# A two-layer decoder kernel: planes cleared from SBUF, shorter rounds, later sums on GpSimd, spare matmuls on TensorE

## The chip, the cores and the metric

The kernel runs on one core of one Trainium2 chip. The metric is the device time of one execution in microseconds (us). The engines are named as in the profile: PE is TensorE's matmul, PEld its weight load, DVE is VectorE, ACT is ScalarE, POOL is GpSimd, SP is SyncE, which issues most DMAs (SPq in the rows is its queue).

## What is computed

Two decoder layers act on x, 4 sequences of 512 tokens with 128 features. Each layer has self-attention (16 heads of 8), cross-attention to a context of 77 tokens, and a feed-forward part with 8 experts and one shared expert. Every part is residual and takes a layer norm of x first. What matters here:

```
x = x + L0_attn(layernorm(x));  x = x + L0_xattn(ctx, ctx, layernorm(x), mask)
# L0 ffn: experts choose tokens, over all scores together
scores = softmax(xf @ gate_weight.T).T;  vals, idx = top_k(scores.reshape(-1), S * 2)
gate = zeros((E, S)).at[idx // S, idx % S].add(vals)
out = einsum('es,esd->sd', gate, expert_outputs) + shared(xf)
x = x + L1_attn(layernorm(x));  x = x + L1_xattn(layernorm(x), ctx)
x = x + L1_ffn(layernorm(x))    # top 2 experts per token, a shared expert
```

In layer 0 a token may be chosen by any number of experts, so its expert rows are added up in memory; in layer 1 each token has exactly two.

## The kernel before, in words

One Python function, `plan()`, writes a single list of steps. `build()` walks this list once for each engine, and each engine emits its own part of every step, so the order of the list is the order in each engine's queue. The stages are SELF0, CROSS0, FFN0, SELF1, CROSS1 and FFN1.

An attention stage is a `stream`: 16 groups n (4 batches of 4 groups of 4 heads), each of 16 score tiles. For a score tile PE makes `max` (L1388), DVE takes its negative maximum (L1789), step `mT` puts the maxima of a group into the stationary operand (ACT's copy to `qm`, L1113), PE makes the score `sc` (L1418), ACT its exponential (L1190), and PE the product `pv` (L1442). 22 `max` steps lead the first `sc`. Side work hangs at positions between them: for batch b the norm (`ln`, `ln2`, `xT`), the projections q, k (`proj`) and v. In SELF0 the norms of batches 1 to 3 lie inside the stream; in SELF1 they lie with the head (L368), one item after every two, together with `sum` of those batches. A projection's high and low halves (ACT `ch`, POOL `cl`, L1043) go to DRAM `planes` by three SP DMAs (L881) and come back as `ks` and `qs` stacks (L901), two groups ahead. ACT's next `proj` waits until POOL made the `cl` before it. POOL also runs `prepare(n)` at fixed `mT` steps: it loads an expert's weights, splits them and stores them.

`sums` are three DRAM arrays of 2176 rows of 128 floats, into which FFN0's expert rows are added by indirect DMA. SP clears them at the start with three DMAs from one DRAM row of zeros, broadcast to all rows (L864 to L866), before the first `planes` store.

FFN0 picks its threshold in 15 rounds, two bits in each: `bit` (DVE compares all scores with three candidates and counts, L1869 to L1871), `bsum` (PE adds over partitions, L1647), `passed` (DVE reads the sum and sets the bits, L1879 to L1883), and then one matmul step of the shared expert (`up` or `down`), whose result DVE adds to x (L2114) ahead of the next `bit`. After the rounds come `choose`, four `place` steps and the first four `list` steps, each a DVE part and a small PE part in turn. Then 39 tiles run: POOL gathers a tile's rows (L1013) 12 tiles ahead, PE does `rup` and `rdown`, and POOL adds the rows to `sums` (L1097) or, in FFN1, stores them to `routed` (L1100). After FFN0, SP loads `sums` back, and DVE adds three parts for each batch to x (`sum`, L2081).

Of the kernel before, what the change touches and what calls it, by code (L numbers as in the profile page):

```python
# [93 lines left out]
def plan():  # L94
# [115 lines left out]
    def self_attention(ph, following=()):  # L210
        def prep(b):

            return (list(zip((1, 4, 5), norm(ph, b))) if ph == SELF0 else []) + [(3, x) for x in self_project(ph, b)]
# [68 lines left out]
    def ffn(ph, before):  # L282
# [27 lines left out]
        if ph == FFN0:  # L310
            side += cross1_context()
            for k in BITS:
                put("bit", k)
                put("bsum", k, h=1)
                put("passed", k)
                for x in shared[:1]:
                    put(*x)
                shared = shared[1:]
            put("choose", h=1)
            for x in ("a", "b", "c", "d"):  # L320
                put("place" + x, h=1)
            lists = [("list", c) for c in range(CHUNKS)]
            for x in lists[:AHEAD // CHUNK]:
                put(*x, h=1)
            lists = lists[AHEAD // CHUNK:]
# [42 lines left out]
    later = [x for b in range(1, B) for x in [(("sum", b), 0)] + norm(SELF1, b)]  # L368
    run(merge(self_head(SELF1) + self1_lead, later, 2))
# [9 lines left out]
def build(nc, a):  # L379
# [61 lines left out]
    with ExitStack() as ctx:  # L441
# [103 lines left out]
        def hidl(unit):  # L545
# [48 lines left out]
                (wf[:, 0:2 * S], wf[:, 2 * S:4 * S], on_words[:, 4 * S:6 * S], on_words[:, 6 * S:8 * S])]  # L594
        back0 = [part.rearrange("p (k t d) -> p k t d", k=NSUM, t=QT) for part in
# [138 lines left out]
        def summed(eng, ph, b):  # L734

            if ph == SELF1:
                eng.wait_ge(sem("sums_added"), b + 1)
# [78 lines left out]
        def _(sp):  # L816
# [47 lines left out]
            for k in range(NSUM):  # L864
                zero_row = a["zq"][0, 0:2 * D].bitcast(F32).partition_broadcast(NT * P + P)
                sp.dma_start(sums[k], zero_row).then_inc(sem("sums_cleared"), 16)  # L866
            issued = {"q": 0, "k": 0}
            for kind, args, hb in steps:
# [66 lines left out]
                if key == ("mT", SELF0, 2):  # L935
                    load_pack(2)
            for i in range(TILES - NY, TILES):
# [17 lines left out]
        def _(pool):  # L955
# [54 lines left out]
            def gather(ph, i):  # L1010
                to, rows, n = gather_slot(ph, i), (tokens0, tokens1)[LAYER[ph]], (ROW0, D)[LAYER[ph]]
                pool.wait_ge(sem("slots_known"), i // CHUNK + 1 if ph == FFN0 else CHUNKS + 1)
# [9 lines left out]
            for kind, args, hb in steps:  # L1022
# [22 lines left out]
                if key == ("proj", SELF0, 0, "k"):  # L1045
# [8 lines left out]
                           .then_inc(sem("v_ones"), 1)  # L1054
                        eng.memset(mnegb[:], 0.0).then_inc(sem("mneg_cleared"), 1)
# [22 lines left out]
                if key in (("list", AHEAD // CHUNK - 1), ("inverse",)):  # L1078
# [3 lines left out]
                    if ph == FFN0:  # L1082
                        pool.wait_ge(sem("gates_stored"), 16)
                        pool.wait_ge(sem("sums_cleared"), 16 * NSUM)
                    for i in range(AHEAD):
                        gather(ph, i)
                if kind == "rdown":
# [3 lines left out]
                    pool.wait_ge(sem("targets_known"), i // CHUNK + 1 if ph == FFN0 else CHUNKS + 1)  # L1091
# [1155 lines left out]
```

## Time and profile before

| | us |
|---|---|
| median of 3 runs | 1273.44 (1270.54 to 1276.26) |
| the profiled execution | 1262.87 |
| its span, first to last instruction | 1260.7 |
| PE busy | 907.1 (72%) |
| DVE busy | 760.3 (60%) |
| ACT busy | 624.9 (50%) |
| POOL busy | 397.7 (32%) |
| mean granted TensorE clock | 0.832 of full speed |

The profiled execution is 10.6 us shorter than the median of the timed runs. Busy shares are means over stages with different limits, so they are read stage by stage: by the chain of work that ended last, by the time line of a stretch, and by the waits. The granted clock of TensorE has two levels here, 0.50 and 1.00 of full speed (1.2 and 2.4 GHz); a number between them is a stretch with both.

### The profile page before, as it was taken

How to read it: one execution, taken by the hardware profiler on the slowest of the kernel's cores; microseconds unless marked ns; L12 is line 12 of the kernel's file. 1: busy time of each engine (PE TensorE's matmuls, PEld its weight loads, DVE VectorE, ACT ScalarE, POOL GpSimd, SP SyncE). 2: the span in 40 equal slices, each digit the busy share in tenths (PEclk: the TensorE clock that was granted, in tenths of full speed). 3: DMA queues.
4: the chain of work that ended last, by engine and by line, in shares of the span. 5: the costliest groups of instructions: out<-in, count | busy, mean ns of one | idle time of the engine just before them, and what ended most of it. 6: DMA issues, size and time to landing. Idle time of an engine off the chain costs nothing.

```text
span 1260.7 us, 23236 instructions
## 1 busy us (share of the span) xinstructions
PE 907.1 (72%) x7440; PEld 490.3 (39%) x7440; DVE 760.3 (60%) x1991; ACT 624.9 (50%) x1174; POOL 397.7 (32%) x442
## 2 busy tenths in 40 slices
PE   2003888898888897557878158989887889839973
PEld 0000222222224554346767012222222667628873
DVE  2003787978634455557763387877983665496544
ACT  1000576667576566103666117867776444425641
POOL 5000102504503333105888305321432000007773
PEclk7555798889799999557998558989998999868987
DMA  6764021212112220005988502311211000015886
GB/s 162 37 36 74 9 89 43 69 41 94 34 31 82 87 72 18 1 2 165 242 211 196 135 17 81 93 34 47 93 51 34 1 10 10 9 59 163 272 247 187
DMA packets 85944, 105.23 MB, mean 83 GB/s; under 512 B 12070, under 2 KB 58695, under 8 KB 85636
## 3 DMA queue, kind: packets, MB, share of 16 engines
q1 hardware_dynamic: 70388, 75.45, 23.0%
q0 software_dynamic: 15440, 28.29, 8.9%
q8 instruction: 65, 1.06, 0.4%
q14 instruction: 51, 0.42, 0.1%
HBM read 79.13 MB, written 28.44 MB: 85 GB/s over the span
## 4 chain that ended last, share of the span: by engine, by line
PE 40%; DVE 15%; issue 9%; DMA 5%; ACT 4%; POOL 4%; SPq 1%; POOLq 0%; DVEq 0%; ACTq 0%
PE pv L1442 6%; PE mx L1388 4%; DVE mneg L1789 3%; PE small L1418 2%; PE small L1316 2%; PE small L1318 2%; PE small L1317 2%; PE mx L1316 2%; PE mx L1318 1%; PE mx L1317 1%; DMA sums<-rope,target 1%; DVE xn L1747 1%; PE small L1477 1%; PE small L1629 1%; PE small L1449 1%
## 5 line engine op out<-in xcount | busy, mean ns | idle before, releaser
L1789 DVE TENSOR_REDUCE mneg<-mx 128x1 f16<-128x512 f32 x512 | 321.8, 686 | 164.3 <-PE mx L1388 162.0
L1190 ACT ACTIVATE pt<-small 128x512 f32<-128x512 f32 (+1 forms) x608 | 330.7, 598 | 177.4 <-PE small L1418 101.8
L1388 PE MATMUL mx<-ks,qs 32*128 32x512 f16 x512 | 137.6, 422 | 153.5 <-DMA qs<-planes 107.3
L1388 PEld LDWEIGHTS mx<-ks,qs 32*128 32x128 f16 x512 | 32.1, 92 | 333.7 <-issue 222.3
L1442 PE MATMUL pv<-pt,va 128*32 128x512 f32 x1024 | 151.4, 666 | 3.2 <-ACT pt L1190 3.0
L1028 POOL TENSOR_TENSOR rstd<-veps,minus_half 128x4 f32<-128x4 f32 x24 | 25.0, 1043 | 406.8 <-DVE veps L1735 406.8
L1418 PE MATMUL small<-qm,ks 32*128 32x512 f16 x512 | 127.2, 403 | 7.2 <-ACT pt L1190 7.1
L1013 POOL DMA_INDIRECT on<-tokens,source x78 | 79.4, 1018 | 94.3 <-issue 59.5
L1043 POOL TENSOR_TENSOR cl<-cf,ch 128x512 f16<-128x512 f32 (+1 forms) x21 | 23.9, 1136 | 172.3 <-ACT ch L1113 172.3
L1629 PE MATMUL small<-of_expert,b1r 128*128 128x128 f16 x312 | 72.4, 232 | 2.6 <-issue 1.3
L1113 ACT ACTIVATE qm<-small 128x512 f16<-128x512 f32 x32 | 19.7, 617 | 108.9 <-PE small L1400 108.9
L1266 ACT ACTIVATE va<-small 128x512 f32<-128x512 f32 x78 | 46.5, 596 | 53.6 <-PE small L1318 52.2
L1097 POOL DMA_INDIRECT sums<-rope,target x39 | 63.0, 1614 | 15.8 <-issue 10.0
L2067 DVE TENSOR_TENSOR va<-va 128x512 f16<-128x512 f32 x78 | 52.8, 686 | 8.7 <-ACT va L1113 8.7
L1784 DVE TENSOR_REDUCE mnegb<-mx 128x4 bf16<-128x308 f32 x64 | 29.7, 480 | 43.8 <-PE mx L1382 43.8
L1113 ACT ACTIVATE ch<-small 128x256 f16<-128x256 f32 (+1 forms) x40 | 14.9, 373 | 79.7 <-PE small L1614 79.5
L1318 PE MATMUL small<-ch,ks 128*128 128x128 f16 x208 | 48.8, 235 | 0.0
L1316 PE MATMUL small<-ch,ks 128*128 128x128 f16 x208 | 48.8, 235 | 0.0
L1317 PE MATMUL small<-cl,ks 128*128 128x128 f16 x208 | 48.8, 235 | 0.0
L1113 ACT ACTIVATE va<-va 128x512 f16<-128x512 f32 x78 | 48.3, 622 | 0.0
L1100 POOL DMA_INDIRECT routed<-rope,target x39 | 41.0, 1050 | 14.6 <-issue 8.5
L1418 PEld LDWEIGHTS small<-qm,ks 32*128 32x128 f16 x512 | 33.5, 94 | 30.4 <-issue 19.9
(354 smaller groups left out, 2286.4 us busy)
## 6 DMA issues: line engine op xcount, KB each, us to landing
ks<-halves SPq DMA_DIRECT2D x52, 256.0 KB
qs<-halves SPq DMA_DIRECT2D x52, 256.0 KB
w1f<-halves SPq DMA_DIRECT2D x26, 256.0 KB
w2f<-halves SPq DMA_DIRECT2D x26, 256.0 KB, 3.5
qs<-planes SPq DMA_DIRECT2D x48, 128.0 KB, 2.2
planes<-ch SPq DMA_DIRECT2D x40, 128.0 KB, 2.3
w1f<-in_w POOLq DMA_DIRECT2D x18, 256.0 KB, 3.0
w2f<-in_w POOLq DMA_DIRECT2D x18, 256.0 KB, 3.1
```

Source lines behind the costliest of these rows:

```text
L1013: eng.indirect_dma_start(gathered[:, to, 0:n], None, rows[:, :], bass.IndirectOffsetOnAxis(ap=source[:, i:i + 1], axis=0))\
L1097: eng.indirect_dma_start(sums[i % NSUM][:, :], at_row, ry[:, k % NY, :], None, compute_op=ALU.add)\
L1113: return eng.activation(out, in_, ACT.Copy)
L1190: eng.activation(pt[0:rows, t % NPT, :], small[0:rows, score_bank[u], :], ACT.Exp, scale=scale)\
L1316: mm(out, lh, rh, start=start, stop=False)
L1317: mm(out, lh, rl, start=False, stop=False)
L1318: return mm(out, ll, rh, start=False, stop=stop)
L1388: mm(mx[:, u % NMX, :], qs[r, slot_of[ph, n], tile(qt)], ks[r, ks_slot[ph, n], :], start=True, stop=True)\
L1418: mm(small[:, score_bank[u], :], ks[r, ks_slot[ph, n], tile(kt)], qm[r, n % 2, :], start=True, stop=True)\
L1442: last = mm(out, vals, pt[:, t, :], start=kt == 0, stop=kt == QT - 1)
L1629: mm(out, b1r[:, tile(ft)], of_expert[:, i:i + 1].to_broadcast([P, P]), start=True, stop=False)
L1789: eng.tensor_reduce(mneg[:, n % 2, qt, r:r + 1], mx[:, u % NMX, :], AX.X, ALU.max, negate=True)\
```

## The change

The broadcast clears at the start are gone. GpSimd sets 128 x 2048 floats of SBUF to zero (`zeros`, a part of `on` that is not yet used). SP copies them into each array of `sums` by two DMAs, after steps `mT` 8, 10 and 13 of SELF0.

In FFN0's rounds the shared expert's step stands ahead of `bsum`, four spare matmuls (`warm`, of 512 columns each, into `pv`, which nobody reads then) follow `bsum`, and the candidates of the next round are made in `passed` by one instruction straight from `inc` and the old `thr`. There are also 9 spare matmuls behind `choose`, 4 behind each `place` and 8 behind each of the first four lists.

The sums and norms of batches 1 to 3 leave SELF1's head and go into its stream. The three adds of such a sum are made by GpSimd, not VectorE; the sum of batch 0 stays.

GpSimd's gathers and scatters wait for a list's semaphore at the first tile of the list only, and for a transposed pair at every second gather.

```diff
@@ self_attention
-            return (list(zip((1, 4, 5), norm(ph, b))) if ph == SELF0 else []) + [(3, x) for x in self_project(ph, b)]
+            first = [] if ph == SELF0 else [(1, (("sum", b), 0))]
+            return first + list(zip((1 if ph == SELF0 else 6, 4, 5), norm(ph, b))) + [(3, x) for x in self_project(ph, b)]
@@ ffn
                 put("bit", k)
-                put("bsum", k, h=1)
-                put("passed", k)
                 for x in shared[:1]:
                     put(*x)
                 shared = shared[1:]
+                put("bsum", k, h=1)
+                put("warm", 4)
+                put("passed", k)
             put("choose", h=1)
+            put("warm", 9)
             for x in ("a", "b", "c", "d"):
                 put("place" + x, h=1)
+                put("warm", 4)
             lists = [("list", c) for c in range(CHUNKS)]
             for x in lists[:AHEAD // CHUNK]:
                 put(*x, h=1)
+                put("warm", 8)
@@ plan
-    later = [x for b in range(1, B) for x in [(("sum", b), 0)] + norm(SELF1, b)]
-    run(merge(self_head(SELF1) + self1_lead, later, 2))
+    run(self_head(SELF1) + self1_lead)
@@ SP
-            for k in range(NSUM):
-                zero_row = a["zq"][0, 0:2 * D].bitcast(F32).partition_broadcast(NT * P + P)
-                sp.dma_start(sums[k], zero_row).then_inc(sem("sums_cleared"), 16)
+            CLEAR_AT = {("mT", SELF0, 8): 0, ("mT", SELF0, 10): 1, ("mT", SELF0, 13): 2}
+            def clear(k):
+                sp.wait_ge(sem("zeros_set"), 1)
+                sp.dma_start(sums[k][0:NT * P].rearrange("(p r) d -> p (r d)", p=P), zeros).then_inc(sem("sums_cleared"), 16)
+                sp.dma_start(sums[k][NT * P:NT * P + P], zeros[:, 0:D]).then_inc(sem("sums_cleared"), 16)
@@ GpSimd
+                        eng.memset(zeros, 0.0).then_inc(sem("zeros_set"), 1)
...
+                if kind == "sum" and args[0]:
+                    pool.wait_ge(sem("mx_read"), dve_emptied(at["rdown", FFN0, TILES - 1]["mx"]))
+                    pool.wait_ge(sem("biased"), B)
+                    for k in range(NSUM):
+                        pool.wait_ge(sem(f"back0_loaded{b}{k}"), 16)
+                        eng.tensor_tensor(xb, xb, back0[b][:, k], ALU.add).then_inc(sem(f"sums_added{b}"), 1)
+                        pool.wait_ge(sem(f"sums_added{b}"), k + 1)
@@ GpSimd, gather (the scatter's wait for targets_known alike)
-                pool.wait_ge(sem("slots_known"), i // CHUNK + 1 if ph == FFN0 else CHUNKS + 1)
+                if i % CHUNK == 0 if ph == FFN0 else i == 0:
+                    pool.wait_ge(sem("slots_known"), i // CHUNK + 1 if ph == FFN0 else CHUNKS + 1)
...
-                        if i + AHEAD >= NG:
+                        if i + AHEAD >= NG and (i + AHEAD - NG) % 2 == 0:
                             helper_filled(pool, helper_of["gathered", ph, (i + AHEAD - NG) // 2])
@@ TensorE
+                elif kind == "warm":
+                    n, = args
+                    once("pv_read", ons_before(("pv", SELF1, 0, 0)))
+                    for _ in range(n):
+                        mm(pv[:], c16("id16"), xh[:, 0], start=True, stop=True)
@@ VectorE, bit and passed
-                    link(eng.tensor_tensor(cand[:], cst(f"or{k}").bitcast(I32), thr[:].to_broadcast([P, 3]), ALU.bitwise_or))
+                    if k == BITS[0]:
+                        link(eng.tensor_copy(cand[:], cst(f"or{k}").bitcast(I32)))
...
-                    link(eng.tensor_tensor(thr[:], thr[:], inc[:], ALU.bitwise_or))
+                    if k:
+                        link(eng.scalar_tensor_tensor(cand[:], cst(f"or{k - 2}").bitcast(I32), inc[:], thr[:].to_broadcast([P, 3]),
+                                                      ALU.bitwise_or, ALU.bitwise_or))
+                    link(eng.tensor_tensor(thr[:], thr[:], inc[:], ALU.bitwise_or), k == 0)
```

## Rows read from the trace of the kernel before

**Rows 1.** Page, part 2: busy tenths of 40 slices of 31.5 us each

```profile
PE   2003888898888897557878158989887889839973
PEclk7555798889799999557998558989998999868987
```

**Rows 2.** Time line of the start: start, duration (us), engine, operation [idle before]

```profile
13.85 41.59 SPq L866 DMA_DIRECT2D sums<-in_zq  x3
18.09 1.15 POOL L1043 TENSOR_TENSOR cl<-cf,ch 128x512 f16<-128x512 f32 x1 [1.56 <-ACT ch L1113]
...
55.49 37.03 SPq L881 DMA_DIRECT2D planes<-ch  x2
113.51 0.80 PE L1388 MATMUL mx<-ks,qs 32*128 32x512 f16 x3 [97.08 <-DMA qs<-planes]
126.14 0.60 ACT L1113 ACTIVATE qm<-small 128x512 f16<-128x512 f32 x1 [107.64 <-PE small L1400]
```

**Rows 3.** Windows: stretch, length, busy us of five engines, clock, DMA share, GB/s

```profile
20.00:105.00 85.00, 0.00 (x0) 0.00 (x0) 0.00 (x0) 0.00 (x0) 4.76 (x10) 0.50 0.63 36
```

**Rows 4.** DMA issues of the whole run: tiles, KB each, median us to landing

```profile
wf<-in_pack SPq DMA_DIRECT2D x1, 1416.0 KB, 6.3
```

**Rows 5.** Time line of SELF1's head

```profile
720.16 1.15 POOL L1043 TENSOR_TENSOR cl<-cf,ch 128x512 f16<-128x512 f32 x1 [1.43 <-ACT ch L1113]
727.33 0.68 PE L1388 MATMUL mx<-ks,qs 32*128 32x512 f16 x2 [9.63 <-DMA qs<-planes]
752.41 0.60 ACT L1113 ACTIVATE qm<-small 128x512 f16<-128x512 f32 x1 [0.91 <-PE small L1400]
```

**Rows 6.** Time line of FFN0's rounds: the first two, and one of the last

```profile
505.81 0.59 PE L1647 MATMUL small<-part,ones 128*128 128x3 f32 x2 [3.63 <-DVE t L1871]
508.17 0.59 PE L1647 MATMUL small<-part,ones 128*128 128x3 f32 x2 [0.46 <-DVE t L1871]
...
548.03 0.59 PE L1647 MATMUL small<-part,ones 128*128 128x3 f32 x2 [1.44 <-DVE t L1871]
550.03 0.29 DVE L2114 TENSOR_TENSOR x<-mx,x 128x128 f32<-128x128 f32 x1 [0.82 <-PE mx L1318]
551.36 0.59 PE L1647 MATMUL small<-part,ones 128*128 128x3 f32 x2 [1.45 <-DVE t L1871]
```

**Rows 7.** Windows of the rounds, the first tiles and the running tiles of FFN0

```profile
505.00:520.00 15.00, 9.44 (x43) 5.36 (x43) 9.33 (x62) 3.72 (x5) 1.15 (x1) 0.50 0.00 0
580.00:584.00 4.00, 4.00 (x54) 3.83 (x52) 3.24 (x19) 1.75 (x4) 3.03 (x4) 0.77 0.43 108
620.00:640.00 20.00, 14.61 (x217) 12.85 (x216) 15.11 (x56) 12.81 (x30) 16.34 (x13) 1.00 0.92 240
```

**Rows 8.** Time line of the places: the second one's first matmul

```profile
559.67 0.59 PE L1574 MATMUL small<-totals,const 128*128 128x1 f32 x2 [0.45 <-DVE prefix L1906]
```

**Rows 9.** Time line of SELF1: a sum, a prepare's ends, four qm

```profile
742.43 2.13 DVE L2081 TENSOR_TENSOR x<-x,va 128x512 f32<-128x512 f32 x3
765.41 1.20 POOL L985 DMA_DIRECT2D w1f<-in_b1r  x2
777.75 1.15 POOL L1004 TENSOR_TENSOR w2l<-w2f,w2h 128x512 f16<-128x512 f32 x1
...
780.12 0.63 ACT L1113 ACTIVATE qm<-small 128x512 f16<-128x512 f32 x1
791.90 0.63 ACT L1113 ACTIVATE qm<-small 128x512 f16<-128x512 f32 x1
...
817.62 0.63 ACT L1113 ACTIVATE qm<-small 128x512 f16<-128x512 f32 x1
836.05 0.60 ACT L1113 ACTIVATE qm<-small 128x512 f16<-128x512 f32 x1 [0.35 <-PE small L1400]
```

**Rows 10.** Time line of GpSimd's own DMA issues: a scatter, and a plain store

```profile
660.92 1.59 POOL L1097 DMA_INDIRECT sums<-rope,target  x1 [0.30 <-issue]
787.59 0.54 POOL L1008 DMA_DIRECT2D halves<-w2h  x1
```

More of the change, by code:

```diff
@@ L594, in build @@
                 (wf[:, 0:2 * S], wf[:, 2 * S:4 * S], on_words[:, 4 * S:6 * S], on_words[:, 6 * S:8 * S])]
+        zeros = on_words[:, 4 * S:4 * S + NT * D]
         back0 = [part.rearrange("p (k t d) -> p k t d", k=NSUM, t=QT) for part in
@@ L736, in summed @@
             if ph == SELF1:
-                eng.wait_ge(sem("sums_added"), b + 1)
+                eng.wait_ge(sem(f"sums_added{b}"), NSUM if b else 1)
             else:
@@ L936, in _ @@
                     load_pack(2)
+                if key in CLEAR_AT:
+                    clear(CLEAR_AT[key])
             for i in range(TILES - NY, TILES):
@@ L1083, in _ @@
                         pool.wait_ge(sem("gates_stored"), 16)
-                        pool.wait_ge(sem("sums_cleared"), 16 * NSUM)
+                        pool.wait_ge(sem("sums_cleared"), 32 * NSUM)
                     for i in range(AHEAD):
                         gather(ph, i)
+                if kind == "sum" and args[0]:
+                    b, = args
+                    xb = x[:, b * QT:(b + 1) * QT, :]
+                    pool.wait_ge(sem("mx_read"), dve_emptied(at["rdown", FFN0, TILES - 1]["mx"]))
[4 more added lines that the diff above has]
+                        pool.wait_ge(sem(f"sums_added{b}"), k + 1)
                 if kind == "rdown":
@@ L1090, in _ @@
                     mx_emptied(pool, at[key]["mx"])
-                    pool.wait_ge(sem("targets_known"), i // CHUNK + 1 if ph == FFN0 else CHUNKS + 1)
+                    if i % CHUNK == 0 if ph == FFN0 else i == 0:
+                        pool.wait_ge(sem("targets_known"), i // CHUNK + 1 if ph == FFN0 else CHUNKS + 1)
                     at_row = bass.IndirectOffsetOnAxis(ap=target[:, i:i + 1], axis=0)
@@ L2075, in _ @@
                     eng.tensor_copy(ry[:, k % NY, :], mx[:, u % NMX, 0:D]).then_inc(sem("mx_read"), 1)
-                elif kind == "sum":
-                    b, = args
-                    xb = x[:, b * QT:(b + 1) * QT, :]
+                elif key == ("sum", 0):
+                    xb = x[:, 0:QT, :]
                     for k in range(NSUM):
-                        dve.wait_ge(sem(f"back0_loaded{b}{k}"), 16)
-                        link(eng.tensor_tensor(xb, xb, back0[b][:, k], ALU.add))
-                    dve.sem_inc(sem("sums_added"), 1)
+                        dve.wait_ge(sem(f"back0_loaded0{k}"), 16)
+                        link(eng.tensor_tensor(xb, xb, back0[0][:, k], ALU.add))
+                    dve.sem_inc(sem("sums_added0"), 1)
                 elif kind == "final":
@@ L2108, in _ @@
                     helper_read(dve, hb)
+                    dve.sem_inc(sem("biased"), 1)
                 elif kind == "down":
```

## The prediction, made before the changed kernel ran

> **What bounds the kernel now.** I read the slices first, to find stretches where no engine is the limit. PE stands at 0 in two of the first four slices, and the clock at 5 (half speed) there, again in two slices near the middle and in two somewhat later [rows 1]. These are the start, FFN0's rounds and SELF1's head, and the change touches all three. Then the time line of each.
>
> At the start, SP issues three broadcast clears from 13.85 us on. The last high and low halves are ready at 18.09 + 1.15 = 19.24 us, but the `planes` store behind the clears takes 37 us to issue alone, and PE's first `max` starts at 113.51, after 97.08 us of waiting for `qs` [rows 2]. From 20 to 105 us nothing computes but 4.76 us of POOL, and the DMA engines, 63% busy, move only 36 GB/s [rows 3]. So a queue of slow small packets bounds the first 113 us.
>
> In the rounds DVE and PE take turns. A round without an add lasts 508.17 - 505.81 = 2.36 us; one with a `down` lasts 551.36 - 548.03 = 3.33, because DVE waits for the twelve matmuls (0.82 us idle) before its add and only then starts the next compare [rows 6]. The clock stays at half speed [rows 7].
>
> In SELF1's head PE starts `max` at 727.33, but the first `qm` follows at 752.41, 25.1 us later [rows 5]. In SELF0, where no sums lie between the 22 leading maxima, the same distance is 126.14 - 113.51 = 12.6 us [rows 2].
>
> **The change part by part.** All against the profiled execution of 1262.87 us, 10.6 under the median of the timed runs; I add the sum to the median at the end.
>
> *The clears.* They leave the queue ahead of the first `planes` store. What is late next is the ordinary chain store, load, `max`. In SELF1 it takes 727.33 - (720.16 + 1.15) = 6.0 us from the end of the second `cl` [rows 5]. At the start that gives 19.24 + 6.0 = 25.3 instead of 113.5, a gain of 88. The remaining start loads share the DMA engines until then: 0 to 5 us, I take 1, since SP's own issues were through by 13.85 [rows 2]. POOL's added memset comes behind the `cl` and is free.
> The three new clears of 1,088 KB go through the same SP queue in the stream. The nearest row is a load of 1,416 KB that lands in 6.3 us [rows 4]; by its rate a clear takes 6.3 x 1088 / 1416 = 4.8 us. Queued behind each is the next `qs` load, needed about nine score steps later; a step is (791.90 - 780.12) / 16 = 0.74 us [rows 9], so 6.6 us. Hidden entirely it costs 0, exposed entirely 14. I take 1. Together -86, between -69 and -88.
>
> *The rounds.* Now the `down` runs before `bsum`, while DVE handles the last sum, and DVE's add falls into the wait for `bsum`. One of the links after `inc` leaves the chain (about 0.15 us). So DVE's round is 2.36 - 0.15 = 2.2. PE has in each round `bsum`, 4 spare matmuls and a step of 1536 columns. At 1.2 GHz 512 columns take 512 / 1.2 = 427 ns: about 0.5 + 1.71 + 1.28 = 3.5 us (`bsum` 0.59 with its tail [rows 6]), and PE would bound the round. At 2.4 GHz about 0.5 + 0.85 + 0.64 = 2.0, and DVE bounds it. Which holds depends on the clock. The rows: at 580 to 584 PE was busy throughout and the clock rose within that stretch; in the running tiles PE stood at 14.61 of 20 us and kept full clock [rows 7]. With the spare matmuls PE is without a gap at half clock, and at 2.0 of 2.2 us at full clock, above the running tiles. So I expect the rise after one or two rounds. From the first `bsum` to the last are 14 distances, 551.36 - 505.81 = 45.6 us [rows 6]; now 2 x 3.3 + 12 x 2.2 = 33, and the last round's add no longer stands ahead of `choose` (3.33 - 2.36 = 1). Gain 14, between 17 (a `bsum` that is faster at full clock) and a loss of 3 (14 x 3.5 = 49).
>
> *Choose, places, first lists.* At full clock the f32 matmuls there (0.59 us each for a first one [rows 8]) get shorter, perhaps 2 us in all; spare matmuls that overhang a gap take about 1 back (4 need 0.86 us, the gap before the second place is 0.45 [rows 8]); the first tiles start at full clock, 1 more. I take -2. At half clock the 9 + 16 + 32 = 57 spare matmuls take 57 x 0.427 = 24 us; half of that, 12, I count as exposed, since the gaps in which PE waits for DVE are short (0.45 us). Bounds -4 to +12. The spare matmuls' own wait, for the last read of `pv`, was met a stage before.
>
> *The later sums.* The head shrinks from 25.1 to 12.6 us: -12.5. The nine adds go to POOL; DVE made three in 2.13 us [rows 9], and POOL's two-input operation on 128 x 512 takes 1.15 [rows 5], 10.4 us in all, beside the stream, and POOL is busy only 32% of the whole span. DVE's `ln` of each batch waits for them, and behind it are all the maxima; only batch 2's sum is near, because POOL first finishes two `prepare`s. The sums' new waits (last tile read, biases added, loads landed) are met before the stream starts.
> The Trainium skill, page "GPSIMD Engine Reference", section "Engine selection", speaks against this: it puts elementwise work on VectorE and calls GpSimd about 2x slower for two inputs. By that ratio an add would be 1.4 us and the nine 12.8 us; the row's 1.15 is milder, and at either price the sums lie off the path, so the sum stays the same.
> Given back: three norms now lie in the stream (DVE, POOL's power, xT). What such a norm does there shows where the next stage's norms already lie in it: a plain group takes 11.8 us (780.12 to 791.90), the one with the first such norm 18.4 (817.62 to 836.05) [rows 9]. That is 6.6 us, with the output projection in it; I take half, 3.3, for each, so 10. A new collision: batch 1's `cl` now follows `prepare(9)` on POOL, 765.41 to 777.75 + 1.15, 13.5 us long [rows 9]; ACT's next `proj` waits for that `cl`, the exponentials queue behind it, and PE behind them. The steps place it 14 to 15 us after `prepare` starts, so 0 to 5 us; I take 1. Together -12.5 + 10 + 1, about -2, between -12 and +8 (all three norms at 6.6).
>
> *GpSimd's waits.* Between its indirect DMAs stands a gap of 0.30 us, between plain ones without a wait none (787.59 + 0.54 meets the next) [rows 10]. Without a wait are now 9 of 27 gathers in FFN0's tiles, 11 of the first 12 and 14 of 27 in FFN1's: 34 x 0.30 = 10.2 us if the wait makes the gap and POOL is the bound throughout, 0 if the indirect DMA makes it itself (it is the same 0.30 before a scatter, which has three waits [rows 10]). FFN1 is bound by PE and weight loads as well; I take -4.
>
> Sum: -86 - 14 - 2 - 2 - 4 = -108; 1262.9 - 108 = 1154.9 for the profiled execution, 1273.4 - 108 = 1165 for the median.
>
> **The rivals.**
> (a) *The clock never rises in the rounds.* 14 rounds at 3.5 us and the full price of the spare matmuls: 16 + 14 over the forecast, 1195. For it: it stood at half speed all along there. Against: with PE busy throughout it rose [rows 7]. Chance 0.06.
> (a2) *The clock swings.* PE idles a little in every round at full clock, the clock falls, PE fills up, it rises again: half of both terms, +15, 1180. Against: the running tiles leave PE more idle and stand at 1.00 [rows 7]. Chance 0.06.
> This is what the Trainium skill, page "TensorE: Matmul & The Clock Gate", section "A second HAM failure mode: psum-queue depth-cycling", tells of another kernel: small idles between groups of matmuls made its clock go to and fro. The running tiles do not bear that out here.
> (b) *SELF1 gives the head back.* In-stream norms at 6.6 each and the POOL collision: +8 in place of -2, 1175. For it: the 18.4 us group [rows 9]. Chance 0.13.
> (c) *The clears stay slow.* If the writes, not the one source row, made 36 GB/s [rows 3], a clear takes 1088 KB / 36 = 30 us and stalls the stream by 30 - 6 each time: 3 x 24 = 72, 1237. Against: the load at 1,416 KB in 6.3 us [rows 4]; the old clears read one DRAM row over and over. Chance 0.04.
> (d) *Slower.* The same place, clears so slow that the stalls exceed 108 us: from 108 / 3 + 6 = 42 us for a clear on (25 GB/s); at 50 us it gives 3 x 44 - 108 = +24, 1297. Nothing in the rows shows so low a rate. Chance 0.02.
> (e) *More than counted.* Clears fully hidden, `bsum` faster, all POOL gaps gone: -88 - 17 - 4 - 2 - 10 = -121, 1152 or less. Chance 0.04.
>
> **How the numbers follow.** The forecast (1153 to 1183) has 0.65. The likeliest time is 1165. A range from 1148 to 1192 takes in the forecast, (a2), (b) and (e), over 0.8. A measurement of this kernel can tell about 0.5% from no change, 6 us; all cases but (d) gain more, and between (c) and (d) little lies near zero: faster 0.97, same 0.01, slower 0.02.
>
> **What would show it.** Right: first `max` near 26 us; the three clears landing in 5 us without a longer group around `mT` 8, 10 and 13; granted clock 1.00 from about the third round to the first tiles, and a distance of 2.2 us between `bsum`s; first `max` to first `qm` of SELF1 12.6 us, with groups of 14 to 16 us where the norms lie. Wrong: a first `max` after 40 us (the stores wait for something else), `bsum`s 3.5 us apart at clock 0.50, or a head that is short with a stream that is longer by as much. If the 0.30 us gaps stand before gathers that no longer wait, the last term is zero.

## The result, and the profile after

The changed kernel takes 1173.64 us (median of 4 runs, 1164.88 to 1179.18) against 1274.85 us for the kernel before (median of 4, 1270.54 to 1284.02), timed together on one chip: ratio 0.919, 95% interval 0.912 to 0.927, 101.2 us faster. The prediction was 1165 us with a range of 1148 to 1192. Executions more than 1.5% longer than the fastest of the same kernel are in no median and no ratio below. The profiled execution took 1174.06 us (span 1171.9), 88.8 less than the profiled one of before.

I cut both time lines at the same landmarks. Each kernel was profiled a second time among the experiments, unchanged, and those columns matter: they show what differs between two executions of the same code. "Stream" is the distance from the first to the last of the 16 `qm` copies.

| us | before | before, 2nd | after | after, 2nd | predicted change |
|---|---|---|---|---|---|
| start to first `max` | 113.5 | 116.3 | 25.0 | 25.1 | -87 |
| first `max` to first `qm` | 12.6 | 12.6 | 12.6 | 12.6 | 0 |
| SELF0, stream | 232.1 | 238.7 | 242.6 | 238.9 | +1 |
| to FFN0's first `bsum` | 147.6 | 153.2 | 153.4 | 148.3 | 0 |
| first to last `bsum` | 45.6 | 45.6 | 34.6 | 33.2 | -13 |
| to FFN0's first gather | 19.7 | 19.7 | 16.3 | 16.3 | -3 |
| first gather to last scatter | 127.5 | 129.1 | 127.3 | 127.8 | with FFN1 -4 |
| to SELF1's first `qm` | 53.9 | 53.7 | 42.1 | 41.5 | -12.5 |
| SELF1, stream | 201.7 | 199.1 | 211.9 | 208.3 | +11 |
| to FFN1's first gather | 182.0 | 183.1 | 181.9 | 181.8 | 0 |
| first gather to last scatter | 107.0 | 106.2 | 106.1 | 106.4 | with FFN0 -4 |

The 14 us that the forecast gave to the rounds stand in two rows, -13 from first to last `bsum` and -1 in the row behind it; the other -2 of that row are `choose`, places and lists. SELF0 and the row behind it differ by up to 7 us between two executions of one kernel, so the profiled pair alone would charge the change with 10.5 + 5.8 = 16 us there that the second pair does not show.

The slices, those of [rows 1] now 29.3 us each:

```profile
PE   3988888888898978887752988998888998839882
PEclk8597779879989989999985598979989999859997
```

The two empty slices of the start are gone, and the rounds (from the end of slice 15 to slice 16) stand at 8 and 9 tenths of the clock where there were fives. Fives are left in slice 2 (SELF0's lead and first groups), 22 and 23 (SELF1's head) and 36 (ahead of FFN1's tiles). The start, which answers to [rows 2], PE then ACT:

```profile
25.04 0.81 PE L1411 MATMUL mx<-ks,qs 32*128 32x512 f16 x3 [8.64 <-DMA qs<-planes]
```

```profile
37.66 0.60 ACT L1136 ACTIVATE qm<-small 128x512 f16<-128x512 f32 x1 [19.40 <-PE small L1423]
```

PE still waits for its first stack, but for 8.64 us instead of 97.08. The moved clears, in the DMA issues of 150 to 275 us and in SP's time line (start, duration, operation):

```profile
sums<-on SPq DMA_DIRECT2D x2, 1024.0 KB, 4.3
...
sums<-on SPq DMA_DIRECT2D x2, 64.0 KB, 4.3
```

```profile
200.16 0.59 SPq L873 DMA_DIRECT2D sums<-on  x1
200.79 0.46 SPq L874 DMA_DIRECT2D sums<-on  x1
```

A clear lands in 4.3 us; the broadcasts, at 36 GB/s, had kept the `planes` stores and with them PE's first `max` waiting until 113.51 [rows 2, 3]. The rounds, which answer to [rows 6, 7]: a `bsum`, the next one 4.28 us later, the one after that, and windows of the rounds and of what follows up to the first gather (stretch, length, busy us of PE, PEld, DVE, ACT, POOL, clock, DMA share, GB/s):

```profile
448.14 0.39 PE L1670 MATMUL small<-part,ones 128*128 128x3 f32 x2 [0.17 <-DVE t L1901]
...
452.43 0.39 PE L1670 MATMUL small<-part,ones 128*128 128x3 f32 x2 [2.35 <-DVE t L1901]
...
455.59 0.54 PE L1670 MATMUL small<-part,ones 128*128 128x3 f32 x2
```

```profile
433.00:440.00 7.00, 6.35 (x30) 3.86 (x31) 4.23 (x30) 0.46 (x2) 0.37 (x1) 0.57 0.00 0
440.00:455.00 15.00, 11.85 (x84) 6.67 (x82) 12.24 (x71) 3.55 (x6) 4.21 (x4) 0.92 0.01 2
455.00:468.00 13.00, 12.33 (x116) 8.48 (x113) 10.36 (x71) 0.00 (x0) 0.00 (x0) 0.96 0.00 0
468.00:484.00 16.00, 13.32 (x84) 7.08 (x83) 11.86 (x63) 0.00 (x0) 0.00 (x0) 1.00 0.15 32
```

The clock is at 0.57 in the first 7 us and at 1.00 from 468 on. Most rounds are 2.08 us apart, but the one from 452.43 to 455.59 took 3.16 us: PE had idled for 2.35 us before it, and its spare matmuls took 1.84 us where the round before needed 1.02. In the second profile PE idled for the same 2.35 us there, the clock stayed at 1.00, and the next `bsum` followed after 2.08 us, at 445.73:

```profile
443.64 0.39 PE L1670 MATMUL small<-part,ones 128*128 128x3 f32 x2 [2.35 <-DVE t L1901]
```

SELF1's head and collision, POOL and ACT, for [rows 5, 9]:

```profile
633.77 1.15 POOL L1055 TENSOR_TENSOR cl<-cf,ch 128x512 f16<-128x512 f32 x1 [1.43 <-ACT ch L1136]
634.88 3.94 POOL L1107 TENSOR_TENSOR x<-x,cross 128x512 f32<-128x512 f32 x3
...
676.76 1.16 POOL L1015 TENSOR_TENSOR w2l<-w2f,w2h 128x512 f16<-128x512 f32 x1
678.61 1.16 POOL L1055 TENSOR_TENSOR cl<-cf,ch 128x512 f16<-128x512 f32 x1 [0.69 <-ACT ch L1136]
```

```profile
653.95 0.60 ACT L1136 ACTIVATE qm<-small 128x512 f16<-128x512 f32 x1 [20.17 <-PE small L1423]
```

From the second `cl` to the first `qm` are 653.95 - 633.77 = 20.2 us, before 752.41 - 720.16 = 32.3 [rows 5]. GpSimd makes three adds in 3.94 us, 1.31 each. The `cl` at 678.61 waited 0.69 us for ACT, not for `prepare`, which had ended at 676.76 + 1.16 = 677.92. GpSimd's gathers, for [rows 10]:

```profile
484.56 1.09 POOL L1025 DMA_INDIRECT on<-tokens,source  x1 [33.00 <-DVE source L1988]
485.95 0.97 POOL L1025 DMA_INDIRECT on<-tokens,source  x1 [0.30 <-issue]
487.22 0.97 POOL L1025 DMA_INDIRECT on<-tokens,source  x1 [0.30 <-issue]
```

The second and third gather wait for no list any more, and the gap of 0.30 us ahead of them is still there.

### The profile page after: what moved, and what is told of

Same layout as the page of the kernel before. It is cut to its first block, busy times and chain, and to the rows that moved or that the text cites. A ratio compares the mean times of both kernels' runs of the same rounds, so it can differ in the third digit from the quotient of the medians.

```text
span 1171.9 us, 23386 instructions
## 1 busy us (share of the span) xinstructions
PE 940.6 (80%) x7557; PEld 489.6 (42%) x7557; DVE 754.2 (64%) x1982; ACT 625.1 (53%) x1174; POOL 410.5 (35%) x452
## 4 chain that ended last, share of the span: by engine, by line
PE 41%; DVE 14%; issue 9%; DMA 8%; POOL 6%; ACT 4%; SPq 1%; POOLq 0%; DVEq 0%; ACTq 0%
PE pv L1465 6%; PE mx L1411 5%; DMA sums<-rope,target 3%; PE small L1441 3%; DVE mneg L1818 2%; PE small L1339 2%; PE small L1341 2%; PE small L1340 2%; POOL sums L1120 1%; DMA w2f<-in_w 1%; PE small L1500 1%; PE small L1472 1%; PE mx L1560 1%; PE mx L1339 1%; POOL on L1025 1%
## 5 line engine op out<-in xcount | busy, mean ns | idle before, releaser
L1411 PE MATMUL mx<-ks,qs 32*128 32x512 f16 x512 | 145.1, 442 | 55.2 <-DVE mneg L1818 33.7
L1465 PE MATMUL pv<-pt,va 128*32 128x512 f32 x1024 | 160.7, 704 | 2.6 <-ACT pt L1213 2.3
L1441 PE MATMUL small<-qm,ks 32*128 32x512 f16 x512 | 133.7, 425 | 7.1 <-ACT pt L1213 7.1
L1120 POOL DMA_INDIRECT sums<-rope,target x39 | 62.4, 1599 | 15.5 <-issue 9.8
L1341 PE MATMUL small<-ch,ks 128*128 128x128 f16 x208 | 47.1, 226 | 0.0
L1352 PE MATMUL small<-const,xn 128*128 128x128 f32 x96 | 20.4, 350 | 33.1 <-DVE xn L1776 32.9
L1339 PE MATMUL small<-ch,ks 128*128 128x128 f16 x208 | 47.0, 226 | 0.0
L1123 POOL DMA_INDIRECT routed<-rope,target x39 | 41.3, 1059 | 14.3 <-issue 8.5
```

The lines of the kernel that those rows point to most:

```text
L1120: eng.indirect_dma_start(sums[i % NSUM][:, :], at_row, ry[:, k % NY, :], None, compute_op=ALU.add)\
L1339: mm(out, lh, rh, start=start, stop=False)
L1341: return mm(out, ll, rh, start=False, stop=stop)
L1411: mm(mx[:, u % NMX, :], qs[r, slot_of[ph, n], tile(qt)], ks[r, ks_slot[ph, n], :], start=True, stop=True)\
L1441: mm(small[:, score_bank[u], :], ks[r, ks_slot[ph, n], tile(kt)], qm[r, n % 2, :], start=True, stop=True)\
L1465: last = mm(out, vals, pt[:, t, :], start=kt == 0, stop=kt == QT - 1)
```

## The experiments

In every experiment the ratio is to the kernel before, timed together with it on one chip; the changed kernel's second one is 0.910 (0.902 to 0.918, median 1170.64 us), its first 0.919. Totals therefore tell apart some 1%, and for less I read the landmarks.

### The clears alone

The kernel before with this part of the change:

```diff
-            for k in range(NSUM):
-                zero_row = a["zq"][0, 0:2 * D].bitcast(F32).partition_broadcast(NT * P + P)
-                sp.dma_start(sums[k], zero_row).then_inc(sem("sums_cleared"), 16)
+            CLEAR_AT = {("mT", SELF0, 8): 0, ("mT", SELF0, 10): 1, ("mT", SELF0, 13): 2}
...
+                        eng.memset(zeros, 0.0).then_inc(sem("zeros_set"), 1)
```

> The kernel before with the planes cleared from SBUF in the stream and nothing else changed. My theory: first max at 25 us instead of 113.5 (-88), about 2 us back at the three clears, and nothing else, so 1275 - 86 = 1189 us; SELF0's distance from first to last qm stays near 232 + 2. Rival: the changed kernel's SELF0 took 242.6 us and CROSS0 153.4 (before: 232.1 and 147.6), and if that belongs to the clears and to the start that has lost its idle time, rather than to the clock of one execution, it shows here too: 10 + 6 us given back, 1275 - 88 + 16 = 1203 us.

Median 1194.89 us, ratio 0.942 (0.932 to 0.952). The first `max`:

```profile
27.11 0.80 PE L1396 MATMUL mx<-ks,qs 32*128 32x512 f16 x3 [8.59 <-DMA qs<-planes]
```

That is 86 to 89 us earlier than in the two profiles of before, and 2 us later than expected. The ratio alone does not decide: it is nearer to the rival's 1203 / 1275 = 0.944 than to the theory's 0.933, and its interval holds both. But SELF0's stream took 235.8 us and the way to the first `bsum` 150.4, between the columns of before, so the 16 us are not given back where the rival put them. SELF1's stream took 211.3 us here, with the very code that took 201.7 and 199.1 before; by its windows the mean granted clock was 0.88, and 0.95 in the second profile of before. So some 10 us went with the clock, in a stage whose code and place this edit leaves alone. Two things changed for a clear here, its source (SBUF, not one DRAM row) and its place in the queue; what each does alone was not run.

### The clears later

```diff
-            CLEAR_AT = {("mT", SELF0, 8): 0, ("mT", SELF0, 10): 1, ("mT", SELF0, 13): 2}
+            CLEAR_AT = {("mT", CROSS0, 3): 0, ("mT", CROSS0, 7): 1, ("mT", CROSS0, 11): 2}
```

> The changed kernel with the three clears not in SELF0 but in CROSS0 (behind mT 3, 7 and 11). In the runs so far SELF0 took 235.5 to 242.6 us from first to last qm with the clears and 232.1 in the kernel before; in three of them all groups but the last, behind the third clear, are those of before (16.9 instead of 13.4 us). My theory: a clear costs up to 3.5 us at one place, and the rest is the clock's doing; without the clears SELF0 is at 232 us, CROSS0 takes what the clears cost there, 0 to 4 us, and the time is 1174 - 2. Rival: the clears and their queue cost SELF0 all its 3.5 to 10.5 us and nothing in CROSS0: 1174 - 7 = 1167 us. Second rival: the clears have no part in it and the clock alone makes SELF0 longer: SELF0 stays above 235 us.

1168.96 us, ratio 0.913 (0.904 to 0.922). Without any clear in it, SELF0's stream still took 242.0 us; CROSS0, now with three clears, took 147.4. From the fourth group of SELF0 on, this execution repeats the first one of the changed kernel within 0.02 us in every group (16.7, 17.5, 20.0 and so on to a last one of 13.4), although that one has clears at 141.5, 200.2 and 221.5 us and this one none. So the second rival holds: a clear cost nothing in SELF0, and the theory's 3.5 us for the third one fall too. Over eight executions with the clears there SELF0 took 235.5 to 242.6 us (mean 238.3), over three without 232.1, 238.7 and 242.0 (mean 237.6). Where the spread lies can be read from windows of the same stretch of SELF0, in the changed kernel and in the run described below as "the sums back in the head", which has the same code in SELF0:

```profile
84.00:92.00 8.00, 7.56 (x34) 1.52 (x28) 4.29 (x8) 4.44 (x9) 0.00 (x0) 0.51 0.11 35
92.00:100.70 8.70, 6.64 (x45) 1.55 (x45) 7.38 (x21) 5.25 (x10) 1.01 (x1) 0.87 0.00 0
100.70:110.00 9.30, 8.64 (x44) 2.15 (x48) 6.97 (x15) 5.55 (x12) 0.00 (x0) 0.63 0.00 0
```

```profile
84.00:92.00 8.00, 7.12 (x52) 1.99 (x52) 7.16 (x13) 6.32 (x13) 0.00 (x0) 1.00 0.12 35
92.00:96.70 4.70, 3.29 (x29) 0.96 (x21) 4.63 (x17) 3.20 (x6) 1.01 (x1) 1.00 0.00 0
96.70:106.00 9.30, 8.01 (x63) 2.32 (x59) 8.73 (x19) 6.95 (x14) 0.00 (x0) 1.00 0.01 2
```

The group that starts near 84 us takes 16.7 us where the clock is 0.51 and 0.87, and 12.7 where it stands at 1.00.

### No spare matmuls

```diff
-                put("warm", 4)
...
-            put("warm", 9)
...
-                put("warm", 4)
...
-                put("warm", 8)
```

> The changed kernel without any of its spare matmuls; the new order of the rounds and the shorter chain stay. My theory: at half clock a round on PE is bsum 0.5 plus the down's 1.28 us, 1.8 in all, under DVE's 2.2, so the order and the shorter chain give most of the rounds' gain by themselves: distances of 2.2 to 2.5 us at a granted clock of 0.50, first to last bsum 33 to 36 us, and 3 to 5 us more in choose, places, lists and first tiles: 1174 + 4 = 1178 us. Rival: the clock is what shortens the rounds; without it a round keeps the 3.3 us of before, first to last bsum 45 us, and the time is 1174 + 11 + 4 = 1189 us.

1174.77 us, ratio 0.926 (0.913 to 0.939), which by itself does not tell theory and rival apart. First to last `bsum` 34.9 us, most rounds 2.29; one of them, and the stretch behind the rounds:

```profile
446.13 0.59 PE L1666 MATMUL small<-part,ones 128*128 128x3 f32 x2 [0.40 <-DVE t L1897]
```

```profile
440.00:455.00 15.00, 11.11 (x84) 9.51 (x84) 11.78 (x71) 0.63 (x2) 2.27 (x2) 0.50 0.01 2
460.00:478.30 18.30, 7.73 (x40) 6.42 (x40) 12.00 (x63) 0.00 (x0) 0.05 (x1) 0.50 0.14 34
```

The clock stays at 0.50 throughout, and yet the rounds are as short as in the changed kernel but for 0.3 to 1.7 us. From the last `bsum` to the first gather are 18.4 us, 2.1 more than with spare matmuls. My theory holds: all 57 + 60 spare matmuls together are worth 2 to 4 us by these stretches.

### The old order of the rounds

```diff
                 put("bit", k)
-                for x in shared[:1]:
-                    put(*x)
-                shared = shared[1:]
                 put("bsum", k, h=1)
                 put("warm", 4)
                 put("passed", k)
+                for x in shared[:1]:
+                    put(*x)
+                shared = shared[1:]
```

> The changed kernel with the shared expert's step behind the end of each round again, as before; the spare matmuls stay. My theory: the add then stands in DVE's own chain again, after twelve matmuls that take 0.64 us at full clock: about 2.1 + 0.7 = 2.8 us for a round with a down, so first to last bsum 42 us instead of 34.6, 1174 + 7 = 1181 us. Rival: the spare matmuls' clock does the work and the order none: rounds of 2.2 us, 1174 us.

1177.12 us, ratio 0.931 (0.920 to 0.941); first to last `bsum` 44.0 us, 9.4 to 10.8 more than in the changed kernel, at full clock but for the first two rounds:

```profile
453.51 0.38 PE L1670 MATMUL small<-part,ones 128*128 128x3 f32 x2 [1.18 <-DVE t L1901]
...
456.63 0.38 PE L1670 MATMUL small<-part,ones 128*128 128x3 f32 x2 [1.18 <-DVE t L1901]
```

```profile
432.00:455.00 23.00, 14.91 (x112) 8.57 (x113) 14.88 (x89) 3.61 (x6) 4.57 (x4) 1.00 0.00 1
455.00:469.00 14.00, 8.20 (x81) 5.42 (x77) 8.21 (x55) 0.00 (x0) 0.00 (x0) 1.00 0.00 0
```

A round takes 3.12 us with the clock at 1.00, more than the 2.29 us of the new order at 0.50. The order gives the gain, and more of it than expected (2.8 us a round, 42 in all). The clock also stays at 1.00 here with PE busy 14.91 of 23 us and idle for 1.18 us ahead of each `bsum`.

### The sums back in the head

SELF1's later sums and norms as before, on DVE (the list of `prep` and the adds go back with them, not shown here); everything else as changed:

```diff
-    run(self_head(SELF1) + self1_lead)
+    later = [x for b in range(1, B) for x in [(("sum", b), 0)] + norm(SELF1, b)]
+    run(merge(self_head(SELF1) + self1_lead, later, 2))
```

> The changed kernel with SELF1's later sums and norms in the head again, the sums on DVE. My theory: the head from second cl to first qm goes back to 32 us (+12), and the stream from first to last qm goes back from 212 to about 202 (-10), so the move was worth about 2 us: 1174 + 2 = 1176 us. Rival: the longer stream of the changed kernel was the clock of one execution, the norms cost nothing there, the stream stays at 212 us and the move was worth its whole 12 us: 1186 us.

1172.15 us, ratio 0.923 (0.914 to 0.932). From the last scatter to the first `qm` 54.0 us (changed kernel 42.1 and 41.5), and the stream 207.2. Over all profiles the stream took 201.7, 199.1, 211.3 and 207.2 us with the norms in the head (mean 204.8), and 211.9, 208.3, 217.2, 220.9, 211.2 and 212.2 with them inside (mean 213.6). So the head gives 12, the stream takes about 9 back, and some 3 us stay, less than the clock moves one execution by. No total can tell that from nothing. The size stays open: of the four in the head, the two with the old start took 201.7 and 199.1 us, the two with the clears moved 211.3 and 207.2, and against those alone the stream takes back 4. That it takes something shows in single groups. The fifth group, where batch 2's norm now lies, took 12.7 us in all four executions with the norms in the head and 15.6 to 17.3 in all six with them inside; windows of it at full clock, here and in the run without spare matmuls:

```profile
713.48:726.15 12.67, 11.50 (x92) 3.72 (x92) 10.24 (x18) 10.89 (x23) 1.54 (x2) 1.00 0.36 106
```

```profile
702.86:718.43 15.57, 13.29 (x88) 3.74 (x80) 13.62 (x33) 11.54 (x22) 4.02 (x4) 1.00 0.00 1
```

So a norm costs 2.9 us there, and the rival, a stream that costs nothing, falls.

### One norm early

Batch 1's sum (on DVE) and norm ahead of the leading maxima, batches 2 and 3 as changed (batch 1's share of `prep` and of GpSimd's adds goes with it, not shown here):

```diff
-    run(self_head(SELF1) + self1_lead)
+    run(self_head(SELF1) + [(("sum", 1), 0)] + norm(SELF1, 1) + self1_lead)
```

> The changed kernel with batch 1's sum (on DVE again) and norm of SELF1 ahead of the leading maxima, where PE waits 10 us for the first stacks and DVE has nothing to do; batches 2 and 3 stay as changed. Theory: the sum (2.1 us) and the norm (about 4) fit into that wait, so from the second cl to the first qm it stays at 20.2 us, up to 2 more, and the first two groups lose the norm's share of the stream, 2 to 3 us: 1174 - 2 = 1172 us. Rival: DVE's sum and norm delay what the stacks wait for, the head grows by 4 to 6 us and the time is 1177.

1175.05 us, ratio 0.913 (0.906 to 0.921). Two lines of POOL and one of ACT give the head:

```profile
619.81 1.15 POOL L1057 TENSOR_TENSOR cl<-cf,ch 128x512 f16<-128x512 f32 x1 [1.43 <-ACT ch L1138]
620.92 1.01 POOL L1042 TENSOR_TENSOR rstd<-veps,minus_half 128x4 f32<-128x4 f32 x1
```

```profile
639.70 0.60 ACT L1138 ACTIVATE qm<-small 128x512 f16<-128x512 f32 x1 [14.82 <-PE small L1425]
```

It stays at 639.70 - 619.81 = 19.9 us: sum and norm fit into the wait, as expected, and the rival falls. But the first two groups took 16.2 + 12.8 = 29.0 us against 14.3 + 15.5 = 29.8, so 0.8 us was gained there instead of 2 to 3. In this one execution a norm's 3 us of the stream were not to be had back.

### GpSimd's waits back

```diff
-                if i % CHUNK == 0 if ph == FFN0 else i == 0:
-                    pool.wait_ge(sem("slots_known"), i // CHUNK + 1 if ph == FFN0 else CHUNKS + 1)
+                pool.wait_ge(sem("slots_known"), i // CHUNK + 1 if ph == FFN0 else CHUNKS + 1)
```

and the same for `targets_known` and for the transposed pairs.

> The changed kernel with GpSimd's waits before each gather and scatter put back as they were. In the changed kernel 0.30 us stand also before gathers that have no wait, and FFN0 took 127.3 us from first gather to last scatter as before (127.5), so my theory now is that the indirect DMA makes the gap itself: the same gaps, FFN0 127 us, FFN1 unchanged, 1174 us. Rival, the prediction's term: the waits cost 4 us, 1178.

1175.74 us, ratio 0.915 (0.907 to 0.923). With the waits, the first gathers again:

```profile
476.24 1.09 POOL L1024 DMA_INDIRECT on<-tokens,source  x1 [31.77 <-DVE source L1986]
477.63 0.97 POOL L1024 DMA_INDIRECT on<-tokens,source  x1 [0.30 <-issue]
478.90 0.97 POOL L1024 DMA_INDIRECT on<-tokens,source  x1 [0.30 <-issue]
```

The same durations and the same 0.30 us as without; FFN0's tiles took 127.8 us, FFN1's 106.5. The waits cost nothing.

### Spare matmuls in the heads and leads

Can the clock be raised for the first groups as well? Three versions put spare matmuls ahead of the first `max` of SELF0 and SELF1 (n of them, where PE is idle for 8.6 and 10.0 us) and m behind each of the 22 leading maxima: n = 20 and 24 with m = 0, the same with m = 1, and n = 38 and 46 with m = 2.

```diff
+    def warm_lead(kind, head, lead, n):
+        run(head)
+        put(kind, n)
+        for x in lead:
+            run([x])
+            if x[0][0] == "max":
+                put(kind, m)
...
```

In the first of these expectations, "the run before" is the version with m = 1, which stands second.

> As the run before, with the spare matmuls ahead of the first max alone and none among the leading maxima. Theory: the clock is up at the first max, and the lead's maxima (213 ns every 570 ns at full clock) leave PE more than half idle, so it falls again: the first groups take 16.9 us as before, 1174 us. Rival: once up it stays up through the lead, and the gain is that of the run before, 1161 us.

> The changed kernel with more spare matmuls: 20 and 24 while PE waits for the first stacks of SELF0 and SELF1 (8.6 and 10.0 us of idle time), and one behind each of the 22 leading maxima there. In the changed kernel the clock stands at 0.50 from SELF0's first max for about 32 us, and the first two groups take 16.9 and 17.0 us where a group at full clock takes 11.8. Theory: spare work without a gap brings the rise into the head; the lead of 12.6 us stays (DVE's 22 reductions set it), the first groups shrink by 4 to 5 us each in SELF0 and by 2 to 4 each in SELF1, about 13 us in all: 1161 us. Rival: the clock does not rise, and a spare matmul at half clock (427 ns) behind each max of 427 ns makes PE the bound of the lead: 22 x 0.854 = 18.8 us instead of 12.6, twice, and the overhang of the heads: 1174 + 12 + 3 = 1189 us.

> As the run with spare matmuls among the leading maxima, but with two behind each (so that two thirds of PE's columns there use all 128 rows), and 38 and 46 ahead of the first max, so that PE has no idle time before it either. In the earlier run PE was busy 5.00 of 5 us in every stretch of SELF0's lead and the clock stayed at 0.50 for 40 us; the heads' spare matmuls ended about 4 us before the first max. Theory A: that idle time let the clock fall, and with the heads filled it stays at 1.00 through the lead: 22 x 3 x 0.213 = 14.1 us instead of 12.6, the first groups 4 to 5 us shorter, about 1174 + 3 - 13 = 1164 us. Theory B: the leading maxima, which use 32 of the 128 rows, let it fall whatever stands around them: 22 x 3 x 0.427 = 28 us for each lead, 1174 + 31 = 1205 us.

m = 0: 1174.86 us, ratio 0.914 (0.906 to 0.921), leads of 12.4 and 12.6 us, first group 16.9: the theory's time, but its reason, maxima that leave PE idle, is not shown, since the clock was as low in the lead of m = 1, where PE was never idle. m = 1: 1196.64 us, ratio 0.931 (0.923 to 0.939), leads of 22.4 and 21.6 us: the rival, with leads longer than its 18.8. m = 2: 1175.92 us, ratio 0.912 (0.903 to 0.921), leads of 17.6 us both, first two groups 17.2 and 16.9. Windows of SELF0's head and lead with m = 1, then with m = 2, where the last line is behind the lead:

```profile
16.00:25.00 9.00, 4.48 (x23) 1.84 (x20) 0.75 (x2) 1.11 (x2) 7.38 (x11) 1.00 0.45 134
25.00:30.00 5.00, 4.68 (x9) 0.89 (x9) 2.78 (x4) 0.00 (x0) 1.31 (x3) 0.54 0.45 138
30.00:47.00 17.00, 17.00 (x33) 3.28 (x33) 11.07 (x16) 0.00 (x0) 0.00 (x0) 0.50 0.00 0
```

```profile
16.00:25.00 9.00, 8.35 (x41) 3.61 (x38) 0.69 (x1) 1.12 (x2) 7.38 (x11) 1.00 0.47 132
25.00:30.00 5.00, 4.89 (x18) 1.23 (x18) 3.66 (x6) 0.00 (x0) 1.29 (x3) 1.00 0.47 138
30.00:42.00 12.00, 12.00 (x44) 2.96 (x43) 9.74 (x15) 0.00 (x0) 0.00 (x0) 1.00 0.01 2
...
50.00:60.00 10.00, 9.03 (x45) 2.19 (x41) 6.01 (x13) 4.88 (x10) 0.00 (x0) 0.50 0.00 0
```

With m = 1 the clock was up before the lead, PE then idled for 4.84 us, and the lead ran at 0.50 although PE was busy 17.00 of 17 us. With m = 2 and only 0.75 us idle ahead it stayed at 1.00 through the lead, whose last spare matmul ended at 44.4 us, and was at 0.50 from 50 us on, with PE busy 9.03 of 10 us. So theory A holds as to the lead's clock, but not as to the gain: the groups behind it are as slow as ever, and the lead is 5 us longer, twice (a `max` and two spare matmuls took 0.86 us in the time line, not three times 0.213). Which of the two, the filled head or the second spare matmul, kept the clock up was not taken apart. None of the versions beats the changed kernel.

### Both kernels once more

> The changed kernel once more, unchanged. The distances from first to last qm in SELF0 were 235.5 to 242.0 us in the runs with the same code there, with the groups going from one set of values to another. Theory: that is the clock, which differs between executions, so this one has a SELF0 between 235 and 243 us and a SELF1 between 211 and 221; the ratio to the kernel before is 0.915 to 0.925.

> The kernel before once more, unchanged, for a second profile. If SELF0's 232.1 us and CROSS0's 147.6 were a lucky clock, this one has SELF0 between 232 and 243 and SELF1 between 202 and 212; if the start without idle time costs SELF0 3 us or more by itself, it stays at 232 us.

The changed kernel: 1170.64 us, ratio 0.910 (0.902 to 0.918), SELF0 238.9, SELF1 208.3 (expected 211 to 221, so a little under). The kernel before, in one execution: 1277.06 us, SELF0 238.7, the way to the first `bsum` 153.2, SELF1 199.1, where 202 or more was expected. (The ratio, the first kernel's SELF1 and the second's SELF1 are a little outside what I had written; the spread of SELF0 is inside.) SELF0's mean granted clock was 0.86 in the first profile of before and 0.83 in this one, so its 232.1 us went with a lucky clock, and that profile's span, 1260.7 against 1275.0 here, was 14 us shorter for the same code.

## Why the prediction came out as it did

**The clears (-86).** Right in place and size: first `max` at 25.04 us where the text had 25.3 and 1 more for the start loads, which did not show; a clear in 4.3 us where it had 4.8. The 1 us in the stream is not there either (the groups are the same with and without clears). Rivals (c) and (d) are out.

**The rounds (-14).** The mechanism was right, the term a little too large: 45.6 to 34.6 and 33.2, plus 1 us behind the last round, makes 12 to 13. The steps: the text took 0.15 us for the link that leaves the chain, and at half clock a round went from 2.36 [rows 6] to 2.29, which is 0.07 in all. It expected two rounds of 3.3 and twelve of 2.2; the first took 3.39, most later ones 2.08, as `bsum` is faster at full clock. What it did not see is one round of 4.28 us, longer for another reason (below). It also leaned on the clock as the condition for the gain; that was so only because the spare matmuls themselves would fill PE at half clock. Without them half clock costs 0.2 us a round.

**Choose, places, lists (-2).** Measured 19.7 to 16.3, -3.4 with the 1 us of the last add. Of it 2.1 are the spare matmuls by the run without them and 1.3 the order and the rest; by the run with the old order, which took 17.9 us there, the order is 1.6.

**The later sums (-2).** Head -12.1 where the text had -12.5, stream about +9 (means, +4 by the closer pair of them) or +10 (profiled pair) where it had +10, collision 0 where it had 1. That the +10 came out near is in part luck: the 18.4 us group of [rows 9], from which 6.6 us for a norm was read and then halved, stood at a clock of 0.77, and in the second profile of before the same group took 15.3 us at 1.00. The excess at full clock is 3.5 us, not 6.6, and what a norm costs by itself is the 2.9 above. Rival (b), 8 us lost, did not come. The adds took 1.31 us each, above the row's 1.15 [rows 5], and lie beside the stream. An estimate by the "~2× slower for 2-input ops" of the Trainium skill, page "GPSIMD Engine Reference", section "Engine selection", from DVE's 0.71 us is 1.4, a little above what this trace has.

**GpSimd's waits (-4): this step failed.** The text weighed whether the wait or the indirect DMA makes the 0.30 us and took -4 between 0 and -10.2. It is 0: the same gap stands with and without waits. The row for it was at hand, the scatter with three waits and the same 0.30 [rows 10]; a gap that does not grow with the number of waits is not made of waits.

**The clock rivals.** (a) is out, the clock rose within the first rounds. (a2) happened once in the profiled execution, at 452.43, for 1.1 us, and in none of the eight other executions with these rounds. The Trainium skill, page "TensorE: Matmul & The Clock Gate", section "A second HAM failure mode: psum-queue depth-cycling", tells of a clock that goes to and fro from small idles between groups. These runs do not bear it out as a cause: all nine executions have the idle of 2.35 us ahead of that round and one fell, and idles of 1.18 us in every round (the old order) left the clock at 1.00.

**The sum.** By landmarks the profiled pair gives -88.5 - 11.0 - 3.4 - 11.8 + 10.2 - 1.1 = -105.6 in the stages that the change touches (the last term FFN0 and FFN1), against -108. The other 16.3 us are SELF0 and the way to the first `bsum`, where the first profile of before was lucky, and -105.6 + 16.3 = -89.3 is the difference of the profiled executions but for 0.5. The median moved by -101.2. Of the 8.6 us by which the result lies above the forecast, 1.4 are the median of before, 1274.85 here and 1273.44 where the forecast starts. Another 2.4 lie in the stages by the profiled pair: FFN0's and FFN1's tiles gave 1.1 instead of 4, the rounds 11.0 instead of 13, and the clears 88.5 instead of 86. The remaining 4.8 are of the size by which executions of one kernel differ, and were not taken apart.

## What to carry to other kernels

Of a change with many parts the one that clears a queue gave over 80% of the gain, and it could be sized to about 1 us by finding, elsewhere in the same trace, the chain that would be left. In a loop where one engine waits for another, moving the other's work into the wait gave some 10 us here, and doubling the clock under 2; so look at the order first. Profile both kernels twice before a difference of a few us in an untouched stage is explained.

## What the runs showed of the hardware

In these runs PE's busy time alone does not tell at which of its two levels the granted clock stands. It fell to 0.50 at the start of a lead and stayed there with PE busy 17.00 of 17 us, where every other matmul was a leading `max` of 32 rows; it stood at 1.00 in another kernel with PE busy 14.91 of 23. The Trainium skill, page "TensorE: Matmul & The Clock Gate", section "Part 1: The HAM clock gate (the "warmup" mystery)", has activity release the throttle; the run with one spare matmul behind each `max` shows a PE without a gap that was not released. What about the leading maxima does it remains open.

One round takes 4.28 us instead of 2.08 where GpSimd works beside it (in the kernel before 4.22 instead of 3.33). DVE and POOL at that place in the changed kernel:

```profile
449.52 0.94 DVE L1914 SCALAR_TENSOR_TENSOR cand<-const,inc,thr 128x3 int32<-128x3 int32 x1
450.50 1.07 DVE L1916 TENSOR_TENSOR thr<-thr,inc 128x1 int32<-128x1 int32 x1
...
453.24 0.22 DVE L1914 SCALAR_TENSOR_TENSOR cand<-const,inc,thr 128x3 int32<-128x3 int32 x1
453.50 0.16 DVE L1916 TENSOR_TENSOR thr<-thr,inc 128x1 int32<-128x1 int32 x1
```

```profile
449.30 2.26 POOL L797 TENSOR_TENSOR cross<-pt,cross 128x512 f16<-128x512 f32 x2 [3.05 <-ACT cross L1136]
```

Two tiny DVE instructions with two SBUF inputs take 0.94 and 1.07 us, in the next round 0.22 and 0.16; GpSimd's two subtractions of 1.13 us run from 449.30 to 451.56, and each DVE instruction ends within 0.02 us of one of them. The Trainium skill, page "SBUF — State Buffer", section "SBUF: two separate sides", tells of a port pair that VectorE (with two SBUF inputs) and GpSimd hold exclusively for a whole instruction, and this trace agrees: 0.94 + 1.07 - 0.22 - 0.16 = 1.6 us of the round. The other 0.6 are a copy of DVE's, which waited 0.71 us for ACT ahead of `passed`. GpSimd's adds in SELF1's stream, from 705.97 to 709.94 for instance, did no such thing to DVE's reductions, which read one input, from PSUM: of the four below, three start beside these adds, and the four took 0.62 us each, where the mean of all is 0.684.

```profile
705.33 2.48 DVE L1818 TENSOR_REDUCE mneg<-mx 128x1 f16<-128x512 f32 x4 [0.29 <-PE mx L1411]
```
